# Images moved in five row pieces instead of four, in a streaming convolution kernel on eight cores

### What does this kernel compute?

```python
def _gn(v, G=32, eps=1e-5):
    B_, C_, H_, W_ = v.shape
    g = v.reshape(B_, G, C_ // G, H_, W_)
    m = jnp.mean(g, axis=(2, 3, 4), keepdims=True)
    s = jnp.var(g, axis=(2, 3, 4), keepdims=True)
    return ((g - m) / jnp.sqrt(s + eps)).reshape(v.shape)
...
yc = _dwconv(xc, cen_tensor)
yh = _dwconv(xh, dir_tensor[:, None, :])
yv = _dwconv(xv, dir_tensor[:, :, None])
yd1 = _dwconv(xd1, dir_tensor[:, :, None] * eye)
yd2 = _dwconv(xd2, dir_tensor[:, :, None] * eye[:, ::-1])
out_cen = mix(cen2cen, yc) + mix(par2cen, yh + yv) + mix(dia2cen, yd1 + yd2)
od_cen = mix(cen2dir, yc)
out_dirs = [od_cen + mix(dir2dir, t) for t in (yh, yv, yd1, yd2)]
...
x = x + _L0_conv_ref(_gn(x), ...)
```

### What was edited?

The table of pieces for images, `QUARTERS`, had four entries, the last one with chunks 3 and 4 together. Its replacement, `SHARES`, has one entry for each of the five chunks. Loads, stores, their semaphores, the statistics' waits and the step at which each transfer is listed follow from the table. Image 0 keeps its own table `PIECES`, and the last image was already stored in five pieces.

```diff
+SHARES = [(c, c) for c in range(NCH)]
 PIECES = [(0, 0), (1, 1), (2, 2), (3, 4)]
-QUARTERS = [(0, 0), (1, 1), (2, 2), (3, NCH - 1)]
...
-        loaded = [[sem(f"loaded{s}_{q}") for q in range(len(QUARTERS))] for s in range(XR)]
-        stored = [[sem(f"stored{s}_{q}") for q in range(len(QUARTERS))] for s in range(XR)]
+        loaded = [[sem(f"loaded{s}_{q}") for q in range(len(SHARES))] for s in range(XR)]
+        stored = [[sem(f"stored{s}_{q}") for q in range(len(SHARES))] for s in range(XR)]
...
             def store(m, q):
-                sp.wait_ge(added, NCH * m + QUARTERS[q][1] + 1)
-                sp.dma_start(quarter(out_d[m, :, :], q),
-                             quarter(images[:, m % XR, :], q)).then_inc(stored[m % XR][q], 16)
+                sp.wait_ge(added, NCH * m + SHARES[q][1] + 1)
+                sp.dma_start(share(out_d[m, :, :], q),
+                             share(images[:, m % XR, :], q)).then_inc(stored[m % XR][q], 16)
...
             for m in (1, 2):
-                for q in range(len(QUARTERS)):
+                for q in range(len(SHARES)):
                     load(m, q)
...
-            load(3, 3)
+            for q in range(3, NCH):
+                load(3, q)
             stack_first(0, 2, 1)
-            for q in range(len(QUARTERS)):
+            for q in range(len(SHARES)):
                 load(4, q)
...
                 for m in range(B - 1):
-                    for q in range(len(QUARTERS)):
-                        if t == NCH * m + QUARTERS[q][1] + STORE_LAG:
+                    for q in range(len(SHARES)):
+                        if t == NCH * m + SHARES[q][1] + STORE_LAG:
                             store(m, q)
                 for m in range(LOADED, B):
-                    for q in range(len(QUARTERS)):
+                    for q in range(len(SHARES)):
                         if t == max(0, NCH * m - LOAD_AHEAD) + q:
                             load(m, q)
...
-                    for q, (first, _) in enumerate(QUARTERS):
+                    for q, (first, _) in enumerate(SHARES):
                         if c == first:
                             dve.wait_ge(loaded[s][q], 16 * len([i for i in range(1, m + 1) if i % XR == s]))
```

More of the change, by code:

```diff
@@ L272, in _, with share @@
         def _(sp):
-            def quarter(ap, q):
-                first, last = QUARTERS[q]
+            def share(ap, q):
+                first, last = SHARES[q]
                 return ap[:, ROW0[first] * HW:(ROW0[last] + ROWS[last]) * HW]
@@ L282, in load @@
                 wait(sp, stored[m % XR][q], 16 * (m // XR))
-                sp.dma_start(quarter(images[:, m % XR, :], q),
-                             quarter(x_d[m, :, :], q)).then_inc(loaded[m % XR][q], 16)
+                sp.dma_start(share(images[:, m % XR, :], q),
+                             share(x_d[m, :, :], q)).then_inc(loaded[m % XR][q], 16)
             def store(m, q):
-                sp.wait_ge(added, NCH * m + QUARTERS[q][1] + 1)
-                sp.dma_start(quarter(out_d[m, :, :], q),
-                             quarter(images[:, m % XR, :], q)).then_inc(stored[m % XR][q], 16)
+                sp.wait_ge(added, NCH * m + SHARES[q][1] + 1)
+                sp.dma_start(share(out_d[m, :, :], q),
+                             share(images[:, m % XR, :], q)).then_inc(stored[m % XR][q], 16)
             def stack_first(m, copy, h):
```

### What does the profiler show before the change?

How to read it: one execution, slowest core, us unless ns; L and a number is a source line. 1 busy time by engine, 2 the same in 40 slices (tenths; PEclk the granted TensorE clock), 3 DMA queues, 4 the chain that set the end, 5 groups by cost and what they waited for, 6 DMA issues and landing times.

```text
span 231.0 us, 9697 instructions; the slowest of 8 cores (225.7 to 231.0 us)
## 1 busy us (share of the span) xinstructions
PE 206.8 (90%) x4130; PEld 165.1 (71%) x4130; DVE 176.6 (76%) x408; ACT 160.5 (69%) x253; POOL 139.7 (60%) x177
## 2 busy tenths in 40 slices
PE   0096879989796999999999999999999999999993
PEld 0053555876486689996898886799777689997691
DVE  4589997957776779798888888889887974554544
ACT  8162895699666488887888878888887897723230
POOL 9457776769935463949585757676776848540000
PEclk9999997999999799999999999999999999999999
DMA  6999993899999899899999999999999939496315
GB/s 140 265 307 354 289 346 83 314 249 353 277 354 339 262 325 309 316 334 357 337 359 350 360 345 343 352 348 351 353 343 339 365 142 346 162 341 254 126 79 204
DMA packets 30570, 68.02 MB, mean 294 GB/s; under 512 B 6976, under 2 KB 20416, under 8 KB 30528
## 3 DMA queue, kind: packets, MB, share of 16 engines
q1 hardware_dynamic: 23808, 54.51, 69.7%
q0 software_dynamic: 6720, 12.91, 16.6%
HBM read 19.05 MB, written 18.87 MB: 164 GB/s over the span
## 4 chain that ended last, share of the span: by engine, by line
PE 54%; DVE 18%; DMA 12%; ACT 6%; SPq 3%; POOL 2%; issue 2%; DVEq 0%; ACTq 0%; POOLq 0%
PE y_ps L724 40%; PE out_ps L737 13%; DMA images<-x 12%; DVE piece_stats L514 6%; DVE y_sb L605 3%; ACT split L430 3%; DVE images L612 2%; ACT xn_piece L424 2%; SPq L288 2%; POOL stacked L266 1%; DVE split L597 1%; ACT y_sb L446 1%; POOL split L375 1%; DVE spread L528 1%; DVE newton L546 1%
## 5 line engine op out<-in xcount | busy, mean ns | idle before, releaser
L724 PE MATMUL y_ps<-stacked,conv_w 128*32 128x480 f16 (+1 forms) x2880 | 180.2, 365 | 1.2 <-issue 1.0
L724 PEld LDWEIGHTS y_ps<-stacked,conv_w 128*32 128x32 f16 x2880 | 123.8, 97 | 25.2 <-issue 3.3
L375 POOL TENSOR_TENSOR split<-xn_piece,split 128x480 f16<-128x480 f32 (+1 forms) x75 | 76.7, 1034 | 53.9 <-ACT split L430 52.1
L446 ACT ACTIVATE y_sb<-y_ps,y_scale 128x480 f16<-128x480 f32 (+1 forms) x80 | 51.5, 644 | 48.1 <-PE y_ps L724 48.1
L737 PE MATMUL out_ps<-y_sb,mix_w 128*32 128x480 f16 (+1 forms) x960 | 81.2, 363 | 0.1
L605 DVE SCALAR_TENSOR_TENSOR y_sb<-y_ps,y_scale,y_sb 128x480 f16<-128x480 f32 (+1 forms) x80 | 55.3, 691 | 31.1 <-ACT y_sb L446 30.6
L430 ACT ACTIVATE split<-images,norm_bias,norm_scale 128x480 f16<-128x480 f32 (+1 forms) x80 | 60.2, 762 | 2.5 <-DVE norm_bias L556 2.5
L514 DVE BATCH_NORM_STATS2 piece_stats<-images 128x6 f32<-128x480 f32 (+1 forms) x80 | 49.5, 632 | 10.2 <-DMA images<-x 10.2
L424 ACT ACTIVATE xn_piece<-images,norm_bias,norm_scale 128x480 f32<-128x480 f32 (+1 forms) x71 | 54.0, 762 | 1.4 <-DVE norm_bias L556 1.1
L737 PEld LDWEIGHTS out_ps<-y_sb,mix_w 128*32 128x32 f16 x960 | 47.6, 97 | 8.5 <-DVE images L612 0.6
L612 DVE SCALAR_TENSOR_TENSOR images<-out_ps,images 128x480 f32<-128x480 f32 (+1 forms) x80 | 50.0, 628 | 0.0
(11 more groups left out here) (40 smaller groups left out, 48.7 us busy)
## 6 DMA issues: line engine op xcount, KB each, us to landing
stacked<-split SPq DMA_DIRECT2D x42, 299.8 KB, 4.3
stacked<-split POOLq DMA_DIRECT2D x84, 149.9 KB, 4.6
out<-images SPq DMA_DIRECT2D x49, 240.0 KB, 5.6
images<-x SPq DMA_DIRECT2D x48, 240.0 KB, 6.2
images<-x SPq DMA_DIRECT2D x16, 432.0 KB, 6.1
out<-images SPq DMA_DIRECT2D x15, 432.0 KB, 6.7
stacked<-split SPq DMA_DIRECT2D x6, 375.0 KB, 4.7
stacked<-split SPq DMA_DIRECT2D x6, 224.5 KB, 4.0
```

The lines of the kernel that those rows point to most:

```text
L375: nc.gpsimd.tensor_tensor(rows(split[:, m % NR, 1, :], at, ROWS[c]), xn(t).rearrange("p (r w) -> p r w", w=HW), rows(split[:, m % NR, 0, : ...
L446: nc.scalar.activation(y_sb[:, t % YS, 0, 0:n], y_ps[:, t % YR, 0:n], ACT.Identity, scale=y_scale[:, 0:1]).then_inc(y_hi_made, 1)
L724: mm = nc.tensor.matmul(y_ps[WIDE * j:WIDE * (j + 1), t % YR, 0:ROWS[c] * HW], conv_w16[:, j, k, :], rows(stacked[:, m % ER, j, :], BASE + ...
```

### How fast was the old version?

| | before |
|---|---|
| time, median of 2 runs (lowest to highest) | 231.55 us (231.34 to 231.76) |
| time of the profiled execution | 233.06 us |
| its span, slowest core (fastest core) | 231.0 us (225.7 us) |
| TensorE matmul busy | 206.8 us, 90% |
| VectorE busy | 176.6 us, 76% |
| ScalarE busy | 160.5 us, 69% |
| GpSimd busy | 139.7 us, 60% |
| moved by DMA | 68.02 MB, 294 GB/s on average |
| image loads | 48 of 240 KB and 16 of 432 KB, 6.2 and 6.1 us to landing (median) |
| image stores | 49 of 240 KB, 15 of 432 KB, 1 of 192 KB, 5.6, 6.7 and 2.1 us to landing |

### What happened to the run time?

Change in run time: +0.42%.

The kernel after the change takes 232.93 us (median of 43 runs) against 232.02 us for the kernel before (median of 42 runs). The ratio is 1.0042, with a 95% interval of 1.0025 to 1.0059: slower by about 0.97 us, which the interval puts between 0.58 and 1.37 us. The slowest cores of the two profiled executions are only 0.2 us apart (231.2 and 231.0 us); the one of before, at 233.06 us, lies 1.0 us above its median.

What follows compares the result with a forecast made beforehand. TensorE was taken to set the pace mid-run, with transfers costing time only in the start-up. The sum 231.55 + 2 + 0.5 gave about 234 us, predicted as 234.0 us, between 230.3 and 238.5 us with 8 chances in 10.

Steps and rivals of the forecast that it cites:

- The place: Start-up, step 18: image 6's chunk 4 load falls behind the stack copies; its statistics wait about 3 us.
- The times of that load: Image 6's chunk 4 load, behind the stack copies: goes out near 67.2 us, lands about 5 us later.
- 2 us at the end: Start-up: image 7's load slips about 2.5 us, overlapping chunk 4's wait; the end moves about 2 us, not won back.
- The 0.5 us for the queue in the steady stretch: Steady stretch: two added issues take 1.0 to 3.0 us per 12.0 us period, about 1.7 us idle; 0.5 us added.
- Smaller pieces at no gain or cost: Transfers in general: smaller pieces land a little sooner, put at nothing.
- The way to the other side: Start-up: chunk 3 finishes sooner, transfers bunch less, the 2.00 us stall shrinks: about 230 us; no separate chance given.

### Why the prediction named the right wait and was wrong in its size

The main cause: with five pieces to an image, the load of the last chunk is listed one step later than when it shared a transfer with the chunk before. For image 6, in the start-up, this step holds the stack copies of image 4, and the load goes out behind them. It lands after VectorE wants it. VectorE works in order and stands, and behind it TensorE stands at the matmuls for the group means, inside a convolution, for 0.97 to 2.87 us on each of the eight cores. With this load put back ahead of the stack copies, and a store put back behind the load of image 7, the kernel in five pieces took 230.66 us, ratio 0.9982 (0.9941 to 1.0023), against 1.0042 (1.0025 to 1.0059) for the change as it is. With the load alone put back it was 1.0018 (0.9990 to 1.0046), and 0.9 of the 1.38 us of matmul time lost from 65 to 85 us came back; the store brought the rest. The kernel before with only this one load split and late was 1.0073 (1.0045 to 1.0101), and 1.0009 (0.9970 to 1.0048) with it split in time.

**The place, right.** The prediction said that the load of image 6's chunk 4 falls behind the stack copies and that its statistics wait about 3 us. They wait 1.88 to 3.78 us on the eight cores.

**The times of that load, each off, and nearly cancelling.** The prediction had it issued near 67.2 us and landing 5 us later. The queue reached it at 63.20 to 64.56 us, because the other cores start their stack copies earlier than the one core that was read, and after the change that core does too. The load, only 192 KB, then took 7.50 us on the slowest core, behind the three stack copies and a store.

**The step that failed: 2 us at the end, added to the time as it was.** The prediction took the stall at the load of image 7, 2.00 us on the one core that was read, let that load slip by 2.5 us from its issue at 67.17 us, and moved the end by about 2 us; with 0.5 us for the steady stretch it forecast 2.5 us more, and 0.97 us was measured. The load does not go out later than in that row: after the change it is issued at 66.14 to 67.73 us on the eight cores. As a mean it slips by 2.1 us, but from 64.8 us. Nor does the new stall add to the old one; it takes its place. While VectorE stands for chunk 4, the load of image 7 lands or nearly lands, and TensorE stands for it at the variances on no core. So the term is the new stall less the old one: as a mean of the cores 1.93 less 0.55 us, 1.38 us, where the measured time has 0.97 us (0.58 to 1.37). One core's row was read as if it were every core's: in the profiled execution of before it was the one core of eight with a 2.00 us stall, where the others had 0 to 0.94 us.

How the loss of the mean core turns into that of the slowest is not shown. On the slowest cores of the two profiled executions the stalls are 2.87 and 2.00 us, 0.87 us apart, but these are two different cores, their spans are only 0.2 us apart, and the nearness to 0.97 us may be chance. In the kernel before with only this load split and late, whose stall grew by about as much (1.34 us of matmul time), the spans of 8 executions against 25 of the kernel before are 1.5 us longer as a mean of the cores and 1.7 us longer on the slowest.

The sum also started from 231.55 us, a median of two executions; that of 42 is 232.02 us.

**The 0.5 us for the queue in the steady stretch: nothing.** The price of the two added issues was real. SyncE's queue waited 16.1 us for ScalarE, as a mean of the cores, ahead of its stack copies from 85 to 200 us, and 6.7 us after the change: 9.4 us of its idle time are used up. TensorE's busy time from 100 to 200 us, as a mean of the cores, is 99.63 us before and 99.76 us after, so no loss shows there. With the stores alone in five pieces the ratio was 0.9990 (0.9962 to 1.0018).

**Smaller pieces at no gain or cost: borne out for the DMA engines.** The hardware queue moved the same 54.51 MB in 28128 packets instead of 23808, and took 69.9% of the 16 engines' time instead of 69.7%. The Trainium skill, in "Perfetto Trace Analysis", section "DMA Optimizations", says that transfers below 2 KB carry a significant overhead, and also that a split may let a task finish sooner where the DMA engines are generally idle. No image transfer here is that small as a whole. If the size is taken as what one partition gets, the pieces that were split, about a quarter of the bytes, went from 3,456 to 1,920 and 1,536 bytes (432, 240 and 192 KB over 128 partitions), and the measured share shows hardly any overhead; the measurement decides. The engines are not idle here (a share of 1.00 from 100 to 150 us), and the late part made the task finish later.

**The way to the other side did not come.** The prediction's rival was that earlier landings shrink the old 2.00 us stall. It did go, but only because a longer one came ahead of it.

**What stays open.** Loads in five pieces with stores in four cost 1.3% (1.0086 to 1.0174), three times the whole change. Its stall at the means is of the same size, 1.5 to 2.9 us. In its profiled execution TensorE is busy 1.6 us less than before from 65 to 85 us and 0.35 us less from 100 to 200 us, which is most of the 2.3 us by which its cores' mean span is longer; but that execution, 233.28 us, was the shortest of seven, and what made five others take 233.5 to 236.2 us is open. Its statistics wait 7.4 us for loads from 85 us on, against 5.6 us before and 4.3 us after the change. Such a wait need not cost anything: it is 7.2 us in the kernel before with the one load split in time, whose ratio is 1.0009. Open as well is whether the one late load alone (1.0045 to 1.0101) costs more than the whole change (1.0025 to 1.0059); the intervals overlap.

### What carries over to other kernels?

When a transfer is split in a queue that issues in program order, look at what stands between the parts at their new steps, above all at a burst like the stack copies: the split by itself had no measurable cost, and one part on the wrong side of the burst cost as much as the whole change or more. List all parts where the whole was, or ahead of the burst. When a new stall comes just ahead of an old one on the same in-order engine, price it as the new one less the old one, and read the old one on all cores: the slowest core's row had 2.00 us, the mean of the eight 0.55 us.

### What did the runs show that was not expected?

A stall seems to cost more than its length where TensorE's clock falls after it. On the slowest core after the change TensorE's granted clock (the last column but two) falls behind the stall, to 0.50 from 74 to 76 us, which is the 1.2 GHz level, and is full again at 78 us. Windows of core 0, and of core 4, whose stall was 2.07 us:

```profile
core 0: us, PE busy (x) PEld busy (x) DVE busy (x) ACT busy (x) POOL busy (x), PEclk, DMA share, GB/s
...
70.00:72.00 2.00, 0.00 (x0) 0.00 (x0) 0.29 (x1) 0.45 (x1) 1.06 (x1) 1.00 0.99 223
72.00:74.00 2.00, 1.35 (x24) 0.68 (x28) 1.97 (x6) 0.00 (x0) 0.00 (x0) 0.77 0.85 217
74.00:76.00 2.00, 2.00 (x28) 1.11 (x24) 1.04 (x3) 1.25 (x3) 0.00 (x0) 0.50 0.98 324
76.00:78.00 2.00, 2.00 (x45) 1.16 (x40) 1.27 (x6) 1.02 (x3) 1.07 (x1) 0.88 1.06 349
```

```profile
core 4: us, PE busy (x) PEld busy (x) DVE busy (x) ACT busy (x) POOL busy (x), PEclk, DMA share, GB/s
...
74.00:76.00 2.00, 2.00 (x54) 1.41 (x48) 1.40 (x4) 1.79 (x4) 0.28 (x1) 1.00 1.03 346
```

From 74 to 76 us the first does 28 matmuls and the other 54. Cores 0, 5 and 7, with stalls of 2.36 to 2.87 us, all fell so and span 231.2, 231.0 and 230.5 us; the five others span 228.5 to 229.8 us at a granted clock of 1.00 from 65 to 85 us. The three are 1.9 us longer on average (230.9 against 229.0 us), with stalls 1.1 us longer (2.6 against 1.5 us). From these an estimate of the clock's share is 0.8 us; no run parts the two. The length of the stall does not decide alone: before the change core 1 fell after 2.00 us, and in the kernel with the one load split and late one core fell after 1.93 us while another stood 2.69 us and kept 1.00. The Trainium skill says in "TensorE: Matmul & The Clock Gate", section "What's actually happening", that the clock has just two levels, 1.2 and 2.4 GHz; by that sentence the 0.77 and 0.88 are windows that hold some of both, and the trace agrees with its 0.50 and 1.00.

A table of pieces for the whole run acted through two places in the queue: with 15 loads and 15 stores more than before, moving one load and one store brought the matmul time from 65 to 85 us, as a mean of the cores, from 18.07 to 19.87 us.
